# Cross-attention and a routed expert layer on one core: routing and row scatter moved into the attention block, the expert norm's weight and bias applied to the rows

## Chip, cores and metric

The kernel runs on one core of a Trainium2 chip (trn2). The metric is the device time of one execution in microseconds, here the median of three runs. A profile of one execution stands beside it. Its engines are TensorE (PE, its weight loads as PEld), VectorE (DVE), ScalarE (ACT), GpSimd (POOL) and SyncE (SP, which issues most of the DMAs).

## What is computed

There are 4 batches of 512 tokens of width 256, a context of 1024 tokens for each batch, and 16 heads of 64. Then comes a layer of 8 experts, of which every token takes two.

```python
x = x + xattn(layernorm(x), ctx_1024)      # layernorm with weight and bias again inside, on both sides
xf = layernorm(x)
logits = xf @ Wg                           # 256 -> 8
top_vals, top_idx = top_k(logits, 2);  gate = softmax(top_vals)
comb = einsum(one_hot(top_idx), gate) * alpha
for e in range(8):
    hdn = layernorm(xf) * ln_w[e] + ln_b[e]
    a = gelu(hdn @ fc1_w[e] + fc1_b[e])    # 256 -> 1024
    out = out + (a @ fc2_w[e] + fc2_b[e]) * comb[:, e:e + 1]
x = x + out
```

## The kernel before

The program has two blocks, and no engine starts the second before all engines have ended the first: at a block's end every engine waits on a barrier.

**Attention block** (lines 88 to 893). The order of all work is written out by hand. There are 4 batches `b`, in each 8 head pairs `m`, in each 8 units `j` (slots) of 128 context rows. In slot (m, j) PE does the scores of the unit three ahead, then the side work of that slot (`side`, from `ended_in`), then `values` of its own unit. ACT does `exp` and `hi` of coming units and its part of the side work, DVE does `clip`, `lo` and its part. Side work is the projection of the next pair (five chunks, `proj`), the transposes of the next batch's tokens (`turn`, at the slots in `TURN_AT`), the output projection (`out`), and for the batch before the gate: statistics, norm, transposes, logits. Every side item takes one of two PSUM banks in turn, and PE waits in `bank_free` until the item two before it has been read. POOL takes the square roots (`latents_root`, `context_root`, `gate_root`) in the order of its own list. Chunk 2 of the projection for the next batch's first pair stands in slot (7, 5) and waits until DVE has split all six turned pieces.

**Expert block** (lines 896 to 1411). First the routing of all 16 token tiles on DVE, in one chain: the best two experts, their shares, each row's rank among the rows of its expert (two kinds of small matmuls on PE), the place of each expert's run. Then POOL writes each token row, 265 numbers with its token number and shares, to both of its places in DRAM with 32 indirect DMAs (line 1061). Beside it run the weights: ACT and DVE split the 32 pieces of the 8 experts into fp16 high and low parts (`weights_hi`, `weights_lo`), the first layer's pieces scaled by the expert norm's weight; the pieces of experts 4 to 7 are loaded into buffers that earlier pieces leave (SP waits for `w_lo_done`). PE multiplies the first layer's weights with the norm's bias (`bias_sums`, line 1298).

Then 39 tiles of 128 sorted rows, two in each pass of `tile_loop`: SP loads a tile, PE transposes it (`turn`), ACT writes its fp16 high part (`x_hi`, one instruction), DVE the low part (`x_lo`), PE multiplies (`fc1`, 4 hidden chunks in each of two halves, laced with `fc2` of the tile before), ACT does four gelus for a half (line 1119), DVE splits the hidden values (`split`, lines 1239 and 1241), sums and scales the output (`y`, lines 1248 to 1256) and picks token numbers and shares of the coming tile (`pick_meta`, lines 1262 and 1263), POOL adds the rows to the result with an indirect DMA. Which expert owns a tile is read into a register of each engine (`owner_of`, line 1226, `value_load`).

Of the kernel before, what the change touches and what calls it, by code (L numbers as in the profile page):

```python
# [14 lines left out]
F32 = mybir.dt.float32  # L15
# [38 lines left out]
CLEARED = -(-TILES // B)  # L54
# [33 lines left out]
def attention_block(nc, A, T):  # L88

    with ExitStack() as ctx:  # L90
# [6 lines left out]
        x1, ident, vec_t, xf, logits = T["x1"], T["ident"], T["vec_t"], T["xf"], T["logits"]  # L97
# [29 lines left out]
        wg = sb("wg", [P, KD, E], F32)  # L127
        o_rec = sb("o_rec", [P, 2, NT], F32)
# [27 lines left out]
        rows_cleared, acc_cleared, blank_done, acc_set = sem("rows_cleared"), sem("acc_cleared"), sem("blank_done"), sem("acc_set")  # L156
# [15 lines left out]

        block = ctx.enter_context(nc.Block())
# [4 lines left out]
        TURN_AT = {(3, 3): 0, (3, 4): 1, (5, 1): 2, (6, 1): 3, (7, 3): 4, (7, 4): 5}  # L178
# [6 lines left out]
        def ended_in(b, m, j):  # L185
# [8 lines left out]
            if b > 0 and m == 4 and j in (3, 4):  # L194
                items.append(("gate", b - 1, j - 3))
            if b > 0 and m == 7 and j == 1:
                items.append(("logits", b - 1))
            if b > 0 and m in (1, 2) and j == 4:
                items.append(("out", b - 1, 1, m - 1))
            if m in (5, 6) and j == 4:  # L200
                items.append(("out", b, 0, m - 5))
            if b == LAST and m == 7 and j in (3, 5):
# [6 lines left out]
                      + [("gate", LAST, k) for k in range(KD)] + [("logits", LAST)])  # L209
# [6 lines left out]
        def emptied(item):  # L216
# [10 lines left out]
            if kind == "logits":  # L227
                return logits_done, at[0] + 1
            return y_added, out_no(*at) + 1

        @block.sync
        def _(sp):
# [3 lines left out]
            rows_v = T["rows"].rearrange("(b t p) d -> b p t d", b=B, p=P)  # L236
# [16 lines left out]
            sp.wait_ge(blank_done, 1)  # L253
            for b in range(B):
# [9 lines left out]
                sp.dma_start(rows_v[b], blank[:].unsqueeze(1).broadcast_to([P, CLEARED, ROW_W])).then_inc(rows_cleared, 16)  # L264
# [10 lines left out]
            sp.wait_ge(rows_cleared, B * 16)  # L275

        @block.gpsimd
        def _(pool):
# [16 lines left out]
            pool.dma_start(wg[:], A["L0_ffn_Wg"].rearrange("(k p) e -> p k e", p=P)).then_inc(wg_in, 16)  # L295

# [43 lines left out]

        @block.scalar
        def _(act):
            for view, row in ((A["L0_xattn_ln_l_w"].rearrange("(k p) -> k p", p=P), ROW_LW),
# [8 lines left out]
                act.dma_start(vec_rows[row:row + view.shape[0], :], view).then_inc(vec_in, 16)  # L352
            act.wait_ge(consts, 3)
# [58 lines left out]

            def side(b, m, j):
# [8 lines left out]
                if b > 0 and m == 4 and j in (3, 4):  # L422
                    gate_copy(b - 1, j - 3)

# [38 lines left out]
            for k in range(KD):  # L463
                gate_copy(LAST, k)
            act.wait_ge(acc_cleared, 16)

        @block.vector
        def _(dve):
# [119 lines left out]
            def gate_logits(b):  # L588
                dve.wait_ge(logits_ready, b + 1)
                dve.tensor_copy(logits[:, b * NT * E:(b + 1) * NT * E],  # L590
                                ps[:, bank_of("logits", b), 0:NT * E]).then_inc(logits_done, 1)

            def side(b, m, j):
# [8 lines left out]
                if b > 0 and m == 7 and j == 1:  # L602
                    gate_logits(b - 1)
                if b > 0 and m in (1, 2) and j == 4:
                    output(b - 1, 1, m - 1)
# [5 lines left out]
            def coming_norms(b, m, j):  # L611

                if m == 1:
                    if j < NT:
                        x_stat(b + 1, j)
                    if j == NT:
                        x_moment(b + 1)
                    if j >= 4:
                        ctx_stat(b + 1, j - 4)
                if m == 2:  # L620
                    if j < 4:
                        ctx_stat(b + 1, j + 4)
                    if j == 4:
                        ctx_moment(b + 1)
                if m == 3 and j >= 6:
# [828 lines left out]
```

## Time and profile before

| | |
|---|---|
| median of three runs | 1148.17 us (1148.13 to 1152.68) |
| profiled execution | 1146.2 us, span 1144.5 us |
| busy share of the span | PE 88%, DVE 80%, ACT 67%, POOL 15% |
| attention, up to its last `values` matmul | 0 to 774.5 us |
| end of attention: last output, gate and logits | 774.5 to 794.7 us |
| routing, weights, scatter | 795 to 872.7 us |
| expert tiles and the copy out | 872.7 to 1144.5 us |

The shares are means over stages with different limits. The granted clock of PE is 1.00 at 2.4 GHz and about 0.50 at 1.2 GHz.

### The profile page before, as it was taken

The numbers are of one execution on the slowest core, as the hardware profiler recorded it, in microseconds if no ns is written. First come the engines' busy times: TensorE is split into PE (matmuls) and PEld (weight loads), VectorE is DVE, ScalarE is ACT, GpSimd is POOL, SyncE is SP. The second block draws the span as 40 slices with busy tenths as digits, with TensorE's granted clock in tenths as the row PEclk, the third lists the DMA queues.
The fourth block names the chain that finished last, engine by engine and source line by source line (L and its number), as shares of the span: only waits on it lengthen the run. The fifth ranks groups of instructions, "written<-read, shape, count | busy, mean of one in ns | idle before, by whom it ended". The sixth has DMA issues, their size and how long they took to land. (4 is left out here: it accounts for less than half of the span.)

```text
span 1144.5 us, 33918 instructions
## 1 busy us (share of the span) xinstructions
PE 1008.6 (88%) x13359; PEld 711.8 (62%) x13360; DVE 920.8 (80%) x1675; ACT 771.1 (67%) x1156; POOL 173.0 (15%) x166
## 2 busy tenths in 40 slices
PE   2799999899999989999989999995974998999893
PEld 1365666566566656656656666675973766767672
DVE  4799988899999889999879989985951666666663
ACT  3799978798888788888779879872631343434341
POOL 3002000001200001110000010001682222222222
PEclk9999999999999999999999999995556999999997
DMA  6300000300000030000030000025561222222223
GB/s 209 108 2 2 3 2 2 105 2 2 21 2 2 2 104 2 21 2 2 2 100 25 2 21 2 2 76 202 193 216 58 38 42 42 42 42 37 46 38 92
DMA packets 39776, 54.66 MB, mean 48 GB/s; under 512 B 2872, under 2 KB 35632, under 8 KB 39504
## 3 DMA queue, kind: packets, MB, share of 16 engines
q1 hardware_dynamic: 31840, 42.18, 11.7%
q0 software_dynamic: 7232, 9.60, 5.2%
q8 instruction: 88, 1.44, 0.5%
q10 hardware_dynamic: 592, 1.24, 0.3%
q14 instruction: 24, 0.20, 0.1%
HBM read 35.90 MB, written 19.21 MB: 48 GB/s over the span
## 5 line engine op out<-in xcount | busy, mean ns | idle before, releaser
L395 ACT ACTIVATE space<-ps 128x1024 f32<-128x1024 f32 x256 | 262.3, 1025 | 97.3 <-PE ps L768 95.3
L539 DVE SCALAR_TENSOR_TENSOR space<-space 128x1024 f16<-128x1024 f16 x256 | 312.2, 1220 | 15.5 <-ACT space L402 14.2
L402 ACT ACTIVATE space<-space 128x1024 f16<-128x1024 f32 x256 | 269.9, 1055 | 4.5 <-DVE space L534 4.1
L785 PE MATMUL ps<-vals,space 128*128 128x65 f16 x2048 | 214.2, 195 | 3.5 <-DVE space L539 2.9
L787 PE MATMUL ps<-vals_lo,space 128*128 128x64 f16 x2048 | 214.0, 193 | 0.0
L789 PE MATMUL ps<-vals_s,space 128*128 128x65 f16 x2048 | 213.6, 195 | 0.0
L785 PEld LDWEIGHTS ps<-vals,space 128*128 128x128 f16 x2048 | 189.9, 98 | 25.8 <-issue 10.0
L787 PEld LDWEIGHTS ps<-vals_lo,space 128*128 128x128 f16 x2048 | 188.4, 99 | 12.2 <-issue 1.4
L534 DVE TENSOR_SCALAR space<-space 128x1024 f32<-128x1024 f32 x256 | 175.4, 685 | 23.6 <-ACT space L395 21.0
L1119 ACT ACTIVATE w_odd<-ps,b_now 128x128 f32<-128x128 f32 x312 | 88.9, 368 | 152.2 <-PE ps L1345 152.2
L789 PEld LDWEIGHTS ps<-vals_s,space 128*128 128x128 f16 x2048 | 188.4, 98 | 0.0
L768 PE MATMUL ps<-qrys,keys_hi 64*128 64x512 f16 x1024 | 155.8, 383 | 0.0
L1343 PE MATMUL ps<-xf,space 128*128 128x128 f16 x624 | 124.9, 222 | 21.9 <-issue 15.7
L1345 PE MATMUL ps<-xf,space 128*128 128x128 f16 x624 | 124.9, 223 | 0.0
L1344 PE MATMUL ps<-xf,space 128*128 128x128 f16 x624 | 124.3, 222 | 0.0
L1362 PE MATMUL ps<-w,w_odd 128*128 x312 | 119.1, 383 | 0.9 <-DVE w_odd L1241 0.9
L1343 PEld LDWEIGHTS ps<-xf,space 128*128 x624 | 61.4, 98 | 65.2 <-issue 37.3
L768 PE MATMUL ps<-qrys,keys_lo 64*128 64x512 f16 x512 | 97.3, 377 | 0.0
L1071 POOL DMA_INDIRECT acc<-xf,token_now x39 | 63.3, 1623 | 203.0 <-DVE xf L1256 199.8
L1364 PE MATMUL ps<-w,w_odd 128*128 x312 | 85.4, 274 | 0.0
L1239 DVE CAST w_odd<-w_odd 128x512 f16<-128x512 f32 x78 | 36.5, 468 | 60.8 <-ACT w_odd L1119 59.6
L1344 PEld LDWEIGHTS ps<-xf,space 128*128 x624 | 61.8, 99 | 3.2
(203 smaller groups left out, 1820.3 us busy)
## 6 DMA issues: line engine op xcount, KB each, us to landing
w_even<-in_L_ffn_fc_w SPq DMA_DIRECT2D x12, 512.0 KB, 4.5
w_odd<-in_L_ffn_fc_w SPq DMA_DIRECT2D x12, 512.0 KB, 5.6
rows_by_expert<-blank SPq DMA_DIRECT2D x4, 1325.0 KB, 11.4
xf<-rows_by_expert SPq DMA_DIRECT2D x39, 132.5 KB, 2.1
w_even<-in_ctx SPq DMA_DIRECT2D x4, 1024.0 KB, 6.7
space<-in_L_ffn_fc_w SPq DMA_DIRECT2D x8, 512.0 KB, 7.2
w_even<-in_x SPq DMA_DIRECT2D x4, 512.0 KB, 7.3
space<-in_L_xattn_Wkv SPq DMA_DIRECT2D x2, 1024.0 KB, 13.2
```

What stands on the lines that cost most here:

```text
L395: act.activation(expo[:, u % E_RING], ps[:, bank:bank + 2, :].rearrange("p a b -> p (a b)"), ACT.Exp, scale=DH ** -0.5, bias=math.log(LO_S ...
L402: act.activation(p_hi[:, u % P_RING], expo[:, u % E_RING], ACT.Copy, scale=1 / LO_SCALE).then_inc(hi_done, 1)
L534: dve.tensor_scalar(e, e, LO_SCALE * math.exp(CLIP), LO_SCALE * math.exp(-CLIP), ALU.min, ALU.max).then_inc(clip_done, 1)
L539: dve.scalar_tensor_tensor(out=p_lo[:, u % P_RING], in0=p_hi[:, u % P_RING], scalar=-LO_SCALE, in1=expo[:, u % E_RING], op0=ALU.mult, op1= ...
L768: ins = pe.matmul(ps[:, S_BANK + 2 * (u % 2) + h, :], k[rows, parity, t], qrys[rows, parity, part], start=i == 0, stop=i == len(terms) - 1)
L785: pe.matmul(o_ps(h, n, OW), p_hi[:, slot, w], vals[:, parity, st, h, 0:OW], start=st == 0 and n == 0, stop=False, skip_group_check=True)
L787: pe.matmul(o_ps(h, n, DH), p_hi[:, slot, w], vals_lo[:, parity, st, h], start=False, stop=False, skip_group_check=True)
L789: ins = pe.matmul(o_ps(h, n, OW), p_lo[:, slot, w], vals_s[:, parity, st, h, 0:OW], start=False, stop=st == ST - 1, skip_group_check=True)
L1343: pe.matmul(out, w_hi, xt_hi[:, parity, k], start=f == 0 and k == 0, stop=False, skip_group_check=True)
L1344: pe.matmul(out, w_hi, xt_lo[:, parity, k], start=False, stop=False, skip_group_check=True)
L1345: ins = pe.matmul(out, w_lo, xt_hi[:, parity, k], start=False, stop=k == KD - 1, skip_group_check=True)
L1362: pe.matmul(ps[:, Y_BANK + parity], hid_hi[:, parity, half, c], w, start=half == 0 and f == 0, stop=False, skip_group_check=True)
```

## The change

- Routing is done in the attention block, for one batch at a time (4 tiles of rows instead of 16), in slots of the next batch: `route_top` to `route_rows` on DVE, `gap_of` on ACT, `ranks` on PE. For the last batch the whole chain follows its logits. Each expert has a fixed region of 2048 rows in DRAM, and `filled` counts on from batch to batch, so a row's place is known without the later batches. POOL scatters each batch's rows at once (`scatter`, 8 indirect DMAs) and waits for all of them at the block's end.
- SP clears the regions with 8 DMAs for each batch, 17 MB in all instead of 5.
- The gate's steps, the turns of the next batch and the second half of the output projection stand in other slots; the turns at (7, 3) and (7, 4) now stand at (7, 1) and (7, 3).
- The expert block begins with a short chain that finds the owner of each tile and its first row (`rows_at`). The weights are scaled by a constant, `bias_sums` is gone, and `x_hi` applies the owner's norm weight and bias to the turned rows: two outputs (fp32 and fp16) for each of two halves of 128. DVE's `x_lo` then reads both from SBUF. `pick` copies the owner's 12 columns (fc1 bias, norm weight, norm bias) and stands at the head of each tile's work on DVE, where `pick_b1` (8 columns) stood behind `x_lo`.

```diff
-        TURN_AT = {(3, 3): 0, (3, 4): 1, (5, 1): 2, (6, 1): 3, (7, 3): 4, (7, 4): 5}
+        TURN_AT = {(4, 3): 0, (4, 4): 1, (5, 1): 2, (6, 1): 3, (7, 1): 4, (7, 3): 5}
...
-            if b > 0 and m == 7 and j == 1:
+            if b > 0 and m == 4 and j == 1:
                 items.append(("logits", b - 1))
-            if b > 0 and m in (1, 2) and j == 4:
-                items.append(("out", b - 1, 1, m - 1))
+            if b > 0 and m == 7 and j == 4:
+                items.append(("rank", b - 1))
+            if b > 0 and m in (0, 1) and j == 4:
+                items.append(("out", b - 1, 1, m))
...
+            def scatter(b):
+                pool.wait_ge(placed, b + 1)
+                pool.wait_ge(gate_const, 4)
+                pool.wait_ge(rows_cleared[b], E * 16)
+                for t in range(NT):
+                    for c in range(2):
+                        pool.indirect_dma_start(T["rows"], bass.IndirectOffsetOnAxis(ap=place_u[:, b, c, t:t + 1], axis=0),
+                                                xf[:, b * NT + t, :], None).then_inc(sorted_rows, 16)
...
+                if b > 0:
+                    gate_root(b - 1)
+                if b < LAST:
                     context_root(b + 1)
                 if b > 0:
-                    gate_root(b - 1)
+                    scatter(b - 1)
             gate_root(LAST)
+            scatter(LAST)
+            pool.wait_ge(sorted_rows, 2 * TT * 16)
...
+                if (m, j) == (5, 0):
+                    route_top(b - 1)
+                if (m, j) == (5, 1):
+                    route_index(b - 1)
...
+                if (m, j) == (7, 6):
+                    route_rows(b - 1)
...
             def x_hi(t, parity):
+
                 act.wait_ge(x_turned, t + 1)
-                act.activation(xt_hi[:, parity].rearrange("p k n -> p (k n)"), ps[:, X_BANK + parity, 0:KD * P],
-                               ACT.Copy).then_inc(x_hi_done, 1)
+                act.wait_ge(picked, t + 1 + FREE[picked])
+                for k in range(KD):
+                    for out in (x_whole, xt_hi):
+                        ins = act.activation(out[:, parity, k], ps[:, X_BANK + parity, k * P:(k + 1) * P], ACT.Identity,
+                                             scale=now[:, parity, KF + k:KF + k + 1],
+                                             bias=now[:, parity, KF + KD + k:KF + KD + k + 1])
+                ins.then_inc(x_hi_done, 1)
...
-            def pick_b1(t, parity):
-                dve.tensor_copy(b1_now[:, parity], b1_all[:, bass.ds(owner_of(t) * KF, KF)]).then_inc(b1_picked, 1)
+            def pick(t, parity):
+                dve.tensor_copy(now[:, parity], pick_all[:].rearrange("p e c -> p (e c)")[:, bass.ds(owner_of(t) * PICKED, PICKED)]
+                                ).then_inc(picked, 1)
...
                     t = 2 * i + parity
+                    if more >= 2 + parity:
+                        pick(t + 2, parity)
                     if more >= 1 + parity:
                         split(t + 1, 1 - parity, 0)
                     if more >= 2 + parity:
                         x_lo(t + 2, parity)
-                        pick_b1(t + 2, parity)
                     if more >= 1 + parity:
                         split(t + 1, 1 - parity, 1)
                     y(t, parity)
```

On POOL, at the end of the attention block, this stood before (the root of the last batch's gate; line 90 is the block's end):

```order
L300 TENSOR_TENSOR g_part<-g_mean_var,eps 128x4
L301 TENSOR_TENSOR g_root<-g_part,minus_half 128x4
L302 TENSOR_TENSOR g_part<-g_mean_var,g_root 128x4
L303 TENSOR_TENSOR g_part<-g_part,g_root 128x4
L304 TENSOR_TENSOR g_part<-g_part,eps 128x4
L305 TENSOR_TENSOR g_part<-g_part,minus_half 128x4
L306 TENSOR_TENSOR g_twice<-g_part,g_root 128x4
L90 UNCONDITIONAL_BRANCH
```

This stands there now (the first DMA row is the scatter of the batch before the last, the second that of the last):

```order
L366 DMA rows_by_expert<-xf,place_u 17280x265 x8
L331 TENSOR_TENSOR g_part<-g_mean_var,eps 128x4
L332 TENSOR_TENSOR g_root<-g_part,minus_half 128x4
L333 TENSOR_TENSOR g_part<-g_mean_var,g_root 128x4
L334 TENSOR_TENSOR g_part<-g_part,g_root 128x4
L335 TENSOR_TENSOR g_part<-g_part,eps 128x4
L336 TENSOR_TENSOR g_part<-g_part,minus_half 128x4
L337 TENSOR_TENSOR g_twice<-g_part,g_root 128x4
L366 DMA rows_by_expert<-xf,place_u 17280x265 x8
```

The last batch's root thus stands behind one scatter and ahead of another.

On DVE, in the second tile of a pass of the loop, from `pick_meta` of one tile to `split` of the next, before:

```order
L1263 COPY mix_next<-xf 128x1
L1237 ISA
L1238 REGISTER_ALU
L1239 CAST w_odd<-w_odd 128x512
L1241 TENSOR_TENSOR w_odd<-w_odd 128x512
```

The same place now (the load of `owner` into a register with what belongs to it, then the copy of the 12 columns):

```order
L1361 COPY mix_next<-xf 128x1
L1324 ISA
L1324 TENSOR_LOAD owner
L1324 ISA x2
L1327 ISA
L1327 COPY now<-pick_all 128x12
L1335 ISA
L1336 REGISTER_ALU
L1337 CAST w_odd<-w_odd 128x512
L1339 TENSOR_TENSOR w_odd<-w_odd 128x512
```

The pick has come between the picking of shares and the split. On ACT, in a tile of the same loop, between the gelus of the two halves, this stood before (line 1119 is gelu, 1109 `x_hi`):

```order
L1119 ACTIVATE w_odd<-ps,b_now 128x128 x4
L1109 ACTIVATE xf<-ps 128x256
L1119 ACTIVATE w_odd<-ps,b_now 128x128 x12
```

This stands there now (1253 is gelu, 1243 `x_hi`):

```order
L1243 ACTIVATE x_whole<-ps,now 128x128
L1243 ACTIVATE xf<-ps,now 128x128
L1243 ACTIVATE x_whole<-ps,now 128x128
L1243 ACTIVATE xf<-ps,now 128x128
L1249 REGISTER_ALU
L1253 ACTIVATE w_odd<-ps,now 128x128 x4
```

One instruction has become four, and the gelus of the second half stand behind them.

## Rows read from the trace of the kernel before

**Rows 1.** Stretch, length; busy us (count) of PE, PEld, DVE, ACT, POOL; clock; DMA.

```profile
795.00:872.00 77.00, 57.11 (x292) 56.64 (x292) 49.04 (x115) 34.88 (x36) 49.69 (x39) 0.50 0.55 183
950.00:1015.00 65.00, 59.43 (x670) 45.17 (x667) 43.80 (x123) 25.71 (x91) 16.26 (x10) 1.00 0.27 41
```

**Rows 2.** The same view, one batch, from boundary to boundary.

```profile
219.95:408.04 188.09, 177.81 (x2624) 118.81 (x2625) 172.59 (x271) 157.03 (x192) 15.68 (x19) 0.98 0.07 20
```

**Rows 3.** Timeline at a batch boundary: start, us, engine, line, work [idle before, releaser].

```profile
219.95 2.18 PE L726 MATMUL ps<-space,w_odd 128*128 128x512 f16 x6 [3.55 <-DVE space L514]
```

**Rows 4.** Busy time and granted clock behind that boundary.

```profile
219.00:225.00 6.00, 5.05 (x47) 3.01 (x48) 3.20 (x5) 2.10 (x4) 1.35 (x1) 0.72 0.96 298
```

**Rows 5.** Timeline of POOL and DVE at the end of attention.

```profile
783.12 0.20 POOL L300 TENSOR_TENSOR g_part<-g_mean_var,eps 128x4 f32<-128x4 f32 x1 [100.80 <-DVE g_mean_var L573]
786.70 1.38 DVE L580 TENSOR_SCALAR xn<-x,g_mean_var,g_root 128x256 f32<-128x256 f32 x4 [3.66 <-POOL g_twice L306]
794.54 0.19 DVE L590 COPY logits<-ps 128x32 f32<-128x32 f32 x1 [5.17 <-PE ps L847]
```

**Rows 6.** Timeline of DVE in the routing chain.

```profile
806.26 0.17 DVE L1202 TENSOR_TENSOR run_start<-run_end,tiles_f 128x8 f32<-128x8 f32 x1
806.47 0.17 DVE L1203 TENSOR_SCALAR run_start<-run_start 128x8 f32<-128x8 f32 x1
```

**Rows 7.** Timeline of POOL and SP, the scatter's first, slowest, last DMA; the next load.

```profile
809.38 1.11 POOL L1061 DMA_INDIRECT rows_by_expert<-xf,place_u  x1 [12.97 <-DVE place_u L1210]
831.95 4.36 POOL L1061 DMA_INDIRECT rows_by_expert<-xf,place_u  x1 [0.30 <-issue]
866.27 0.96 POOL L1061 DMA_INDIRECT rows_by_expert<-xf,place_u  x1 [0.30 <-issue]
868.83 0.82 SPq L1021 DMA_DIRECT2D xf<-rows_by_expert  x2
```

**Rows 8.** Timeline around the weights, and the first expert matmul.

```profile
795.44 0.17 DVE L1161 TENSOR_SCALAR lnw_all<-vec_t 128x16 f32<-128x16 f32 x1 [0.71 <-PEq L90]
826.07 2.47 DVE L1158 SCALAR_TENSOR_TENSOR space<-w_even,lnw_all,space 128x1024 f16<-128x1024 f32 x2
846.20 1.06 ACT L1098 ACTIVATE w<-w_odd 128x1024 f16<-128x1024 f32 x1 [1.30 <-DMA w_odd<-in_L_ffn_fc_w]
847.27 1.28 ACT L1123 ACT_TABLE_LOAD   x1
872.68 0.29 PE L1343 MATMUL ps<-xf,space 128*128 128x128 f16 x1 [0.52 <-DVE xf L1233]
```

**Rows 9.** Timeline of DVE in the tile loop, and before it (the last two).

```profile
1019.33 0.15 DVE L1263 COPY mix_next<-xf 128x1 f32 x1
1032.19 0.15 DVE L1263 COPY mix_next<-xf 128x1 f32 x1
...
872.90 0.15 DVE L1263 COPY mix_next<-xf 128x1 f32 x1
873.65 0.17 DVE L1229 COPY b_now<-b_all 128x8 f32 x1 [0.60 <-issue]
```

**Rows 10.** Timeline of ACT: gelus of a half; activations with scale and bias from columns.

```profile
1027.69 1.14 ACT L1119 ACTIVATE w_odd<-ps,b_now 128x128 f32<-128x128 f32 x4 [1.42 <-PE ps L1345]
...
206.37 0.59 ACT L380 ACTIVATE qrys<-ps 128x512 f16<-128x512 f32 x1
...
214.19 0.77 ACT L372 ACTIVATE affine<-ps,vec_t 128x512 f32<-128x512 f32 x1
214.85 0.78 ACT L372 ACTIVATE space<-ps,vec_t 128x512 f16<-128x512 f32 x1
215.51 1.03 ACT L395 ACTIVATE space<-ps 128x1024 f32<-128x1024 f32 x1
...
11.02 2.07 ACT L359 ACTIVATE w_even<-w_even,x_shift,x_twice 128x256 f32<-128x256 f32 x4 [5.19 <-POOL x_shift L312]
```

**Rows 11.** Waits in the loop (890 to 1110 us): us in total, times, longest.

```profile
ACT w_odd L1119 <- PE ps L1345: 132.0, 68, 3.3
```

More of the change, by code:

```diff
@@ L208, in attention_block @@
         last_items = ([("attn", PAIRS - 1)] + [("out", LAST, OUT_TAIL, q) for q in range(2)]
-                      + [("gate", LAST, k) for k in range(KD)] + [("logits", LAST)])
+                      + [("gate", LAST, k) for k in range(KD)] + [("logits", LAST), ("rank", LAST)])
         ITEMS = first_items + slot_items + last_items
@@ L228, in emptied @@
                 return logits_done, at[0] + 1
+            if kind == "rank":
+                return ranks_read, at[0] + 1
             return y_added, out_no(*at) + 1
@@ new lines, in route_top, with route_index, route_gap @@
+            def route_top(b):
+                dve.wait_ge(logits_done, b + 1)
+                for t in range(NT):
+                    ins = dve.max(top[:, t, :], logits[:, t, :])
+                link(ins)
+            def route_index(b):
+                for t in range(NT):
+                    ins = dve.max_index(top_at[:, t, :], top[:, t, :], logits[:, t, :])
+                link(ins)
+            def route_gap(b):
+                dve.tensor_tensor(gap[:], top[:, :, 1], top[:, :, 0], ALU.subtract).then_inc(gap_done, 1)
+                link(dve.tensor_copy(top_no[:], top_at[:]))
@@ new lines, in route_place, with route_rows @@
+            def route_place(b):
+                dve.wait_ge(ranks_ready, b + 1)
+                ranks = ps[:, bank_of("rank", b), 0:NT * E].rearrange("p (t e) -> p t e", e=E)
+                link(dve.tensor_tensor(place[:], ranks, filled[:].unsqueeze(1).broadcast_to(wide), ALU.add))
+                ins = dve.tensor_tensor(filled[:], filled[:], ps[:, bank_of("rank", b), NT * E:(NT + 1) * E], ALU.add)
+                ins.then_inc(ranks_read, 1)
+            def route_rows(b):
+                for c in range(2):
+                    link(dve.tensor_tensor(mix[:], chosen[:, c], place[:], ALU.mult))
+                    link(dve.tensor_reduce(place_f[:, c], mix[:], AX.X, ALU.add))
+                dve.tensor_copy(place_u[:, b], place_f[:]).then_inc(placed, 1)
@@ L701, in _ @@
             gate_logits(LAST)
+            route_top(LAST)
+            route_index(LAST)
+            route_gap(LAST)
+            route_chosen(LAST)
+            route_both(LAST)
+            route_share(LAST)
+            route_mix(LAST)
+            route_place(LAST)
+            route_rows(LAST)
         @block.tensor
@@ L1119, in gelu @@
                     ins = act.activation(hid[:, half, c], ps[:, H_BANKS[parity][half], c], ACT.Gelu_apprx_tanh,
-                                         bias=b1_now[:, parity, half * 4 + f:half * 4 + f + 1], scale=1 / F_SCALE)
+                                         bias=now[:, parity, half * 4 + f:half * 4 + f + 1], scale=1 / F_SCALE)
                 ins.then_inc(gelu_done, 1)
-            act.activation(gap_exp[:], gap[:], ACT.Gelu_apprx_tanh)
+            act.activation(owner_e[:], tile_no[:], ACT.Gelu_apprx_tanh)
             x_hi(0, 0)
@@ L1265, in _ @@
             for t in range(2):
-                pick_b1(t, t)
+                pick(t, t)
+            for t in range(2):
                 x_lo(t, t)
```

380 lines of the change are left out of this document (191 added, 189 removed).

## The prediction, made before the change was run

> **What bounds the kernel now.** I read the times by stage first, then the timeline of each engine where stages meet, last the waits in the tile loop.
>
> The attention block is shared by PE and DVE. From one batch boundary to the next, 188.09 us, PE is busy 177.81 and DVE 172.59 [rows 2]. Of the 10 us that PE stands still, 3.55 lie at the boundary itself: chunk 2 of the next pair's projection waits for the split of the last turned piece, and its six matmuls then take 2.18 us [rows 3], since the granted clock is 0.72 on average in the six microseconds around, between the levels 2.4 and 1.2 GHz, after that idling [rows 4]. There are three such boundaries.
>
> Between attention and the tiles nothing is bound by arithmetic. From 795 to 872 us the chain is routing on DVE, then 32 indirect DMAs on POOL, which begin at 809.38 and end at 867.23 [rows 7]. The weights are ready long before: the last piece's high part is written at 847.26 [rows 8]. The first expert matmul starts at 872.68 [rows 8].
>
> In the tile loop two tiles take 12.86 us (1032.19 less 1019.33 [rows 9]) and PE is busy 59.43 of 65 us [rows 1]. ACT waits 132 us for PE [rows 11]: the loop is bound by PE, ACT has slack. So one should watch what a longer ACT step does to the engine beside it.
>
> **The change part by part.** I count in the profiled execution's own time, 1146.2 us.
>
> **Attention, -7.** The last turn stands at (7, 3) instead of (7, 4), one slot (2 to 3 us) earlier ahead of the chunk that waits. That removes 2.0 to 3.55 us of each wait, and the low clock with it: 6 us times 0.28 is 1.7 us [rows 3, 4]. I take 3.7 a boundary, 11 for three. Against it stand three batches of routing on DVE of about 5 us each (worked out below), 15 us. They fall into slots of pairs 5 to 7, where DVE has room: it idles 15.5 us in a batch [rows 2], but with 5 more and a batch 3.7 shorter it is busy 177.6 of 184. I charge 1 us a batch, 3 in all, and 1 for the rank matmuls and the bank waits of displaced items. -7; bounds -13 (the whole wait goes, routing is hidden) and 0 (DVE becomes the bound and eats it). The 17 MB of clearing runs on SP's queue behind the loads that each batch needs and is asked for a batch later: nothing, and if it were late only POOL's scatter would wait.
>
> **End of attention, +4.5.** `gate_root(LAST)` stands on POOL behind the scatter of the batch before, whose places are ready only in slot (7, 6), about 775. An indirect DMA costs 0.96 us plus 0.30 between two where DVE idles, and starts 0.9 us after its places [rows 7]. Eight from 776 on end near 787 with a little hindrance, while the root was begun at 783.12 and its user started at 786.70 [rows 5]. So 3.8 us, and 0.7 for `route_rows`, which stands ahead of the last pair's output on DVE. DVE's norm, the transposes and the logits are queued behind this root. Bound below: 3; above see the third rival.
>
> **Routing of the last batch, +17.4.** It now stands whole ahead of the barrier. A small linked DVE step takes 0.21 us from start to start [rows 6]. 4 top-8 searches and 4 index searches (1.1 us together, an estimate) and some 19 steps make 5.1 us from logits to places. Then 0.9 us to the first DMA, 8 times 1.26 less the last 0.30, and 1.6 from the last DMA's end to its landing (867.23 to 868.83 [rows 7]): 12.3. The barrier costs what it did, 0.7 us [rows 8]. With the 4.5 the expert block starts 21.9 later, its first DVE step at 817.3 instead of 795.44.
>
> **Weights.** DVE has constants of POOL to wait for and 17 small steps, 5.4 us in all, so `weights_lo` begins at 822.7 and goes on without the break that routing made. Piece 17, the 16th behind the first, ended at 827.35 before, counting its 1.28 us from 826.07; at 1.19 us a piece [rows 8] it now ends at 822.7 + 17 x 1.19 = 842.9. This end frees the first buffer of the last eight pieces. Before, the last of these had landed 18.85 us later, when ACT took it up at 846.20 [rows 8]; so now at 861.8. Then ACT's high part 1.06, the table load 1.28 and its first use 0.22, the new `x_hi` 1.5 (below), `x_lo` and its signals 0.6: first matmul at 866.5, 6 us earlier than 872.68. Were DVE the bound and not the loads, 3.4 us earlier still; -2 is the other end, for a slower scatter. The 128 bias matmuls that go were hidden behind the scatter. The 24 other scatter DMAs are hidden in attention, where POOL is busy 15.68 us of a batch [rows 2].
>
> **The tile loop, +20.** Here a new circle arises. `x_hi` needs `pick`. `pick` stands on DVE behind `pick_meta`, this behind `y`, this behind the split of the second half, which needs ACT's gelus, and ACT's next gelus of a second half stand behind `x_hi`. Step by step: from the end of the four gelus (1027.69 + 1.14 = 1028.83 [rows 10]) to the start of the last copy of `pick_meta` at 1032.19 [rows 9], 3.36 us; in the other tile of a pass I take 0.1 less. From that copy to a picked copy behind a register load, 0.75, and the copy 0.17 (872.90 and 873.65 [rows 9]). Signal 0.05. `x_hi`, four activations. Then four gelus, 1.14 less 0.11 of overlap. Without `x_hi` that is 5.36 a tile.
>
> No row has `x_hi`'s shape. The same operation on 512 columns of PSUM takes 0.78 us, and the next starts 0.66 later [rows 10]. Plain copies from PSUM take 0.59 us for 512 columns and 1.03 for 1024 [rows 10], 0.85 ns a column; 384 columns fewer leave 0.45 and 0.33, so four take 0.45 + 3 x 0.33 = 1.44 or, with some 0.02 more between each two, 1.5: I put 1.51. Below, four gelus of just this width take 1.14; above, four of twice the width and from SBUF take 2.07 [rows 10]. The Trainium skill, in "ScalarE: Activation LUTs", What ACT_TABLE_LOAD costs, gives an activation a fixed 186 ns, 93 ns for each scale or bias taken from a column, and a like overlap. By an estimate from it, `x_hi` would take 1.64 us, and the sum would be 5 us higher. The rows bear the rule out in kind (four gelus with one such operand in 1.14 us, a little under my four with two) and come out lower; I keep 1.51.
>
> Two tiles are then 2 x 6.87, less 0.1, plus 0.2 for the branch and an instruction more: 13.85 us or so against 12.86. DVE's low part and PE's next tile fit in: `x_lo` ends 0.5 us after `x_hi`, and PE's half is ready for gelu about 0.3 us before ACT is free. 1.0 us for each of 19 passes, and 1 for the ends: 20. With 1.14 it would be 5.5, with 2.07 some 41.
>
> Sum: 1146.2 - 7 - 6 + 20 = 1153.2. The median of the runs lies 2.0 above the profiled execution, so **1155 us**, 0.6% slower than 1148.17. What this measurement can tell from no change I set at 0.5%, 5.7 us.
>
> **The rivals.**
>
> **The loop stays PE's (faster).** If DVE's sequencer reads the owner ahead and `x_hi` costs what gelu does, the circle is about 6.5 us a tile and PE keeps the beat. For it: ACT has 132 us of slack in the loop [rows 11], and the register load for `y` is partly hidden today. Against it: the read stands behind `pick_meta` in DVE's list, and 0.75 was measured for just this pair. It decides at about 6.43 us a tile, 0.44 below my circle. At 5 to 6 us for the loop: 1148.2 - 13 + 5.5 = 1140.5.
>
> **DVE takes the gain of attention back.** With 177.6 of 184 us filled, the linked steps of routing may delay `lo`, on which `values` waits. Then attention gives 0: 1155 + 7 = 1162. For it: PE waits for DVE in most of the waits of that block. Against it: PE is three units ahead with scores.
>
> **POOL is kept off while DVE works.** Beside the weights' low parts an indirect DMA took up to 4.36 us instead of 0.96 [rows 7]. If all eight ahead of the last root took that, they would end at 776 + 8 x 4.66 = 813, and the root would be late by 30 instead of 3.8: 1155 + 26 = 1181. Against it: DVE is mostly idle there. The Trainium skill, in "SBUF — State Buffer", SBUF: two separate sides, says that DVE and GpSimd share a pair of ports under an exclusive lock, for DVE's operations with two SBUF inputs too; by that rule the slow DMAs are those beside line 1158, and the trace agrees, 4.36 against 0.96 us, though weight loads ran in the same stretch.
>
> **How the numbers follow.** The forecast case, the circle with part of attention's gain, has 0.50 and spans 1147 to 1163. The first rival has 0.20, the second 0.17, the third 0.08; 0.05 is for what I have not seen. The range 1140 to 1168 leaves out the third rival and about half of the first. Faster by over 0.5% (below 1142.4): most of the first rival, 0.18. Within 0.5%: the rest of it and about two fifths of the forecast case, 0.26. Slower (above 1153.9): 0.56.
>
> **What would show it.** A beat of two tiles near 13.9 us, with DVE idle ahead of the picked copy and ACT waiting in `x_hi` for it rather than for PE; four activations of about 1.5 us; PE idling about 1 us in every tile; the first expert matmul 13 us earlier than 872.68 (6 and 7); no wait of over 1 us at chunk 2 of a boundary; the last root behind eight indirect DMAs. A beat of 13.2 or less makes me wrong to the fast side, DVE full and PE waiting for DVE in pairs 5 to 7 to the slow side.

## The result, and the profile after

The changed kernel takes 1158.06 us (median of 7 runs, 1156.7 to 1160.57) where the kernel before takes 1151.09 (7 runs in turn with it, 1148.13 to 1154.5). The ratio is 1.0068, 95% interval 1.0047 to 1.0089: slower by 0.5 to 0.9%. The prediction was 1155 against 1148.17, a ratio of 1.0059. The profiled execution took 1157.4 us, its span is 1155.6.

| stretch of the profiled execution, us | before | change, predicted | change, measured |
|---|---|---|---|
| first to last `values` matmul | 724.8 | -7 | 723.5 (-1.3) |
| to the last batch's logits on DVE | 20.2 | +4.5 | 22.5 (+2.3) |
| to DVE's first step in the expert block | 0.9 | +17.4 | 20.2 (+19.3) |
| to the first expert matmul | 77.2 | -28.0 | 43.6 (-33.6) |
| to the end of the span | 271.8 | +20 | 296.6 (+24.8) |

**Attention.** The view of busy time by stretches, of the kernel before, for five of the eight pairs of the second batch (pairs 0, 2, 3, 4 and 7; from one `o_rec` of DVE to the next; columns as in [rows 1]):

```profile
229.59:249.29 19.70, 19.70 (x312) 12.80 (x312) 19.09 (x27) 18.23 (x23) 0.00 (x0) 1.00 0.01 2
271.60:294.02 22.42, 22.42 (x336) 15.15 (x335) 22.20 (x42) 20.33 (x27) 3.05 (x2) 1.00 0.07 25
294.02:318.80 24.78, 22.32 (x320) 14.55 (x318) 23.10 (x42) 20.57 (x26) 5.47 (x7) 0.93 0.01 3
318.80:339.82 21.02, 20.71 (x320) 13.73 (x319) 20.98 (x33) 19.30 (x25) 0.00 (x0) 1.00 0.01 2
388.80:417.73 28.93, 24.31 (x336) 16.31 (x335) 21.47 (x31) 20.57 (x26) 2.35 (x1) 0.94 0.34 102
```

The same pairs of the changed kernel:

```profile
225.88:247.86 21.98, 21.50 (x329) 14.74 (x329) 19.98 (x29) 17.77 (x22) 0.00 (x0) 1.00 0.51 117
270.41:292.97 22.56, 21.47 (x322) 13.31 (x316) 22.53 (x42) 21.09 (x28) 6.54 (x7) 1.00 0.01 2
292.97:314.81 21.84, 19.62 (x312) 13.16 (x312) 21.81 (x43) 18.83 (x23) 3.65 (x2) 1.00 0.01 3
314.81:341.21 26.40, 24.19 (x336) 15.73 (x334) 22.60 (x36) 20.31 (x26) 0.00 (x0) 0.94 0.01 2
390.36:413.87 23.51, 21.59 (x332) 14.00 (x330) 21.90 (x37) 20.75 (x26) 0.21 (x1) 1.00 0.50 139
```

Pair 7, the one with the boundary, falls from 28.9 to 23.5 us, pair 3 from 24.8 to 21.8. But pair 0, which now carries an item of the output projection, grows by 2.3, and pair 4, which now carries the logits and two turns, by 5.4. Pair 2 lost its output item, yet is no shorter: DVE is busy 22.53 of its 22.56 us, PE only 21.47. The sum of the eight pairs is 188.1 before and 188.0 after. The boundary wait itself went as forecast, from 3.55 to 0.83 us [rows 3], at the full clock; the new long wait is in pair 4, ahead of the logits (timeline of PE in the changed kernel, the boundary and pair 4):

```profile
216.54 1.46 PE L871 MATMUL ps<-space,w_odd 128*128 128x512 f16 x6 [0.83 <-DVE space L567]
320.40 1.95 PE L992 MATMUL ps<-wg,xf_t 128*128 128x8 f32 x16 [1.69 <-DVE qrys L527]
```

**From attention to the tiles.** The timeline of POOL, then of DVE, in the changed kernel (answers to [rows 5, 7, 8]):

```profile
783.83 0.21 POOL L331 TENSOR_TENSOR g_part<-g_mean_var,eps 128x4 f32<-128x4 f32 x1
800.38 1.04 POOL L366 DMA_INDIRECT rows_by_expert<-xf,place_u  x1 [13.03 <-DVE place_u L709]
809.32 0.96 POOL L366 DMA_INDIRECT rows_by_expert<-xf,place_u  x1 [0.30 <-issue]
```

```profile
787.47 1.38 DVE L633 TENSOR_SCALAR xn<-x,g_mean_var,g_root 128x256 f32<-128x256 f32 x4 [5.51 <-POOL g_twice L337]
795.30 0.19 DVE L643 COPY logits<-ps 128x32 f32<-128x32 f32 x1 [5.16 <-PE ps L992]
799.92 0.17 DVE L709 CAST place_u<-place_f 128x8 uint32<-128x8 f32 x1
815.46 0.41 DVE L1296 COPY pick_all<-vec_t 128x64 f32<-128x64 f32 x3 [15.36 <-PEq L92]
```

The last root starts right behind the eighth indirect DMA, the last batch's routing takes 4.8 us (795.30 to 800.09), the scatter begins 0.3 us later, and DVE stands 15.36 us at the barrier. The first expert matmul starts at 859.09, 13.6 us earlier than before [rows 8].

**The loop.** Timeline of DVE, then of ACT, in the changed kernel, over two tiles:

```profile
1004.56 0.15 DVE L1361 COPY mix_next<-xf 128x1 f32 x1
1005.40 0.17 DVE L1327 COPY now<-pick_all 128x12 f32 x1 [0.69 <-issue]
1011.40 0.15 DVE L1361 COPY mix_next<-xf 128x1 f32 x1
1012.53 0.27 DVE L1327 COPY now<-pick_all 128x12 f32 x1 [0.98 <-issue]
1018.72 0.15 DVE L1361 COPY mix_next<-xf 128x1 f32 x1
```

```profile
1005.61 0.46 ACT L1243 ACTIVATE x_whole<-ps,now 128x128 f32<-128x128 f32 x1 [0.89 <-DVE now L1327]
1006.65 0.46 ACT L1243 ACTIVATE xf<-ps,now 128x128 f16<-128x128 f32 x1
1006.99 1.15 ACT L1253 ACTIVATE w_odd<-ps,now 128x128 f32<-128x128 f32 x4
1012.83 0.46 ACT L1243 ACTIVATE x_whole<-ps,now 128x128 f32<-128x128 f32 x1 [1.04 <-DVE now L1327]
```

Two tiles take 14.16 us (1018.72 less 1004.56) instead of 12.86 [rows 9]. The circle can be read off: gelu of a second half at 1006.99, split, `y`, the shares picked at 1011.40, the register load and the loop's branch, the picked columns at 1012.53, `x_hi` at 1012.83, gelu of the next second half at 1014.21. ACT waits in `x_hi` for `now`, not for PE. In the view of waits (890 to 1110 us) the first line is the wait of [rows 11], fallen from 132.0 us. PE's waits for `x_lo`, which follows `x_hi`, have grown (4 of them, 4.2 us in all, before), and the last two lines are new:

```profile
ACT w_odd L1253 <- PE ps L1417: 77.4, 32, 2.6
PE ps L1415 <- DVE xf L1332: 37.6, 31, 1.4
ACT x_whole L1243 <- DVE now L1327: 30.6, 31, 1.2
DVE now L1327 <- issue: 25.7, 31, 1.0
```

### The profile page after: what moved, and what is told of

Same layout as the page of the kernel before. It is cut to its first block and busy times, and to the rows that moved or that the text cites. A ratio compares the mean times of both kernels' runs of the same rounds, so it can differ in the third digit from the quotient of the medians.

```text
span 1155.6 us, 33817 instructions
## 1 busy us (share of the span) xinstructions
PE 950.6 (82%) x13103; PEld 653.7 (57%) x13104; DVE 937.2 (81%) x1740; ACT 813.9 (70%) x1276; POOL 167.1 (14%) x167
## 5 line engine op out<-in xcount | busy, mean ns | idle before, releaser
L587 DVE TENSOR_SCALAR space<-space 128x1024 f32<-128x1024 f32 x256 | 178.4, 697 | 23.4 <-ACT space L441 21.1
L1253 ACT ACTIVATE w_odd<-ps,now 128x128 f32<-128x128 f32 x312 | 89.3, 378 | 98.0 <-PE ps L1417 98.0
L1415 PEld LDWEIGHTS ps<-xf,space 128*128 x624 | 61.4, 98 | 92.8 <-issue 64.9
L1209 POOL DMA_INDIRECT acc<-xf,token_now x39 | 60.8, 1560 | 267.8 <-DVE xf L1354 264.9
L366 POOL DMA_INDIRECT rows_by_expert<-xf,place_u x32 | 36.8, 1150 | 360.6 <-DVE place_u L709 352.1
## 6 DMA issues: line engine op xcount, KB each, us to landing
rows_by_expert<-blank SPq DMA_DIRECT2D x32, 530.0 KB, 12.7
```

The source lines that it names most:

```text
L587: dve.tensor_scalar(e, e, LO_SCALE * math.exp(CLIP), LO_SCALE * math.exp(-CLIP), ALU.min, ALU.max).then_inc(clip_done, 1)
L1253: ins = act.activation(hid[:, half, c], ps[:, H_BANKS[parity][half], c], ACT.Gelu_apprx_tanh, bias=now[:, parity, half * 4 + f:half * 4 + ...
L1415: pe.matmul(out, w_hi, xt_hi[:, parity, k], start=f == 0 and k == 0, stop=False, skip_group_check=True)
```

## The experiments

All edits are on the changed kernel unless it is said otherwise. Pairs and stretches are read in one profile of each kernel.

### The loop: the copy earlier

```diff
+            pick(2, 0)
...
-                    if more >= 2 + parity:
-                        pick(t + 2, parity)
...
                         split(t + 1, 1 - parity, 1)
+                    if more >= 3:
+                        pick(t + 3, 1 - parity)
                     y(t, parity)
```

> The change with one edit: the copy of a tile's 12 columns stands on DVE ahead of y and pick_meta of the tile before instead of behind them. Theory (the circle through y, pick_meta, pick and x_hi sets the beat of the loop, 14.17 us for two tiles in the change): the wait of x_hi for the copied columns goes, PE sets the beat again, 12.9 to 13.1 us for two tiles, and the time falls by some 20 us, to 1134 to 1140. Rival (ACT's four activations or DVE's total work fill the beat, wherever the copy stands): the beat stays at 13.9 to 14.2 and the time within 3 us of 1158.

1138.5 us (4 runs), ratio to before 0.9877 (0.9841 to 0.9914). Timeline of DVE, four tiles apart, with the picked copy now ahead of `y`:

```profile
1007.16 0.17 DVE L1327 COPY now<-pick_all 128x12 f32 x1
1010.04 0.15 DVE L1361 COPY mix_next<-xf 128x1 f32 x1
...
1036.08 0.15 DVE L1361 COPY mix_next<-xf 128x1 f32 x1
```

(1036.08 - 1010.04) / 2 = 13.02 us for two tiles. The same instructions, one of them elsewhere, and nearly all of the loss in the loop is gone (12.86 before): the theory holds, the rival falls.

### The loop: a longer step of ACT

```diff
-                    for out in (x_whole, xt_hi):
+                    for out in (x_spare, x_spare_h, x_whole, xt_hi):
```

> The change with each of x_hi's four activations issued a second time into a spare tile, so x_hi takes about 2.9 us instead of 1.5; nothing else differs. Theory (x_hi lies on the circle): each tile is longer by the whole 1.38 us, the beat of two tiles 14.17 + 2.76 = 16.9 us, the time about 1158 + 53 = 1211. Rival (ACT's waits for PE in the loop, 98 us in all, take it up): a beat under 14.8 and a time under 1170.

1211.89 us (one run). Timeline of DVE, two tiles apart:

```profile
1007.46 0.15 DVE L1363 COPY mix_next<-xf 128x1 f32 x1
...
1024.53 0.15 DVE L1363 COPY mix_next<-xf 128x1 f32 x1
```

17.07 us for two tiles, where 16.9 was expected. The longer `x_hi` lengthens the beat in full, though ACT still waits 76.1 us for PE ahead of its gelus (890 to 1110 us): an engine with slack holds the loop, because one of its steps lies on a circle. Whether it is the same circle in both tiles is not shown. `x_hi` waits for `now` in one tile of two only (13 times in that stretch), in the other it follows gelus that wait up to 3.9 us for PE; and the granted clock is 0.50 for 3.4 us of each pass, where the change keeps 1.00 through the loop.

### Ahead of the tiles: the root first

```diff
-                if b > 0:
+                if 0 < b < LAST:
                     scatter(b - 1)
             gate_root(LAST)
+            scatter(LAST - 1)
```

> The change with the last batch's root on POOL ahead of the scatter of the batch before. Theory (the eight indirect DMAs ahead of the root delay it by the 1.9 us from the moments, 781.95, to its start at 783.83): the root starts at about 782.0, the first expert matmul comes about 1.9 us earlier, at 857.2. Rival (the eight DMAs now run beside DVE's norm and slow down, at up to 4.4 us each, and push the last scatter back): the last scatter starts after 803 and the first expert matmul is no earlier than 859.

1155.0 us (one run). Timeline of POOL:

```profile
782.45 0.20 POOL L331 TENSOR_TENSOR g_part<-g_mean_var,eps 128x4 f32<-128x4 f32 x1 [125.17 <-DVE g_mean_var L627]
795.41 0.96 POOL L366 DMA_INDIRECT rows_by_expert<-xf,place_u  x1 [0.30 <-issue]
```

From the last `values` matmul to the first expert matmul it is 84.2 us (773.71 to 857.89) instead of 86.3: 2.1 us, all of what the queue cost. The first two of the eight DMAs run beside DVE's norm and take 1.04 and 0.96 us; the rival falls.

### Ahead of the tiles: the last scatter behind the barrier

```diff
-            scatter(LAST)
-            pool.wait_ge(sorted_rows, 2 * TT * 16)
+            pool.wait_ge(rows_cleared[LAST], E * 16)
+            pool.wait_ge(sorted_rows, 2 * LAST * NT * 16)
...
+            for t in range(NT):
+                for c in range(2):
+                    pool.indirect_dma_start(...).then_inc(last_sorted, 16)
...
             sp.wait_ge(owners_done, 3)
+            sp.wait_ge(last_sorted, 2 * NT * 16)
```

> The change with the scatter of the last batch alone moved behind the barrier: POOL issues its eight DMAs at the head of the expert block, beside the splitting of the weights, and SP waits for them ahead of the first tile load. Theory (the scatter ahead of the barrier holds up the weights, which set the first expert matmul): DVE begins the expert block at about 801 instead of 815.46, the last weight piece lands 13 to 15 us earlier, the first expert matmul at 844 to 847 instead of 859.1 and the time falls by 12 to 15 us. Rival (beside DVE's low parts the eight DMAs take up to 4.4 us each, or slow the weight loads): the rows are in place only at 845 or later, and the first matmul comes no more than 6 us earlier.

1143.45 us (one run). Timeline of DVE, POOL and PE:

```profile
802.26 0.40 DVE L1302 COPY pick_all<-vec_t 128x64 f32<-128x64 f32 x3 [0.70 <-PEq L92]
807.04 2.35 DVE L1298 SCALAR_TENSOR_TENSOR space<-w_even,space 128x1024 f16<-128x1024 f32 x2
809.39 1.97 POOL L1205 DMA_INDIRECT rows_by_expert<-xf,place_u  x1 [0.30 <-issue]
813.93 1.97 POOL L1205 DMA_INDIRECT rows_by_expert<-xf,place_u  x1 [0.30 <-issue]
846.30 0.28 PE L1421 MATMUL ps<-xf,space 128*128 128x128 f16 x1 [3.09 <-DVE xf L1338]
```

From the last logits (796.77) to the first expert matmul it is 49.5 us instead of 63.8: 14.3 less. The scatter is done at 815.9, twenty microseconds ahead of the first tile load at 835.86, although three of its DMAs took 1.97 us beside the weights' low parts.

### Attention: the turns of the change in the kernel before

```diff
-        TURN_AT = {(3, 3): 0, (3, 4): 1, (5, 1): 2, (6, 1): 3, (7, 3): 4, (7, 4): 5}
+        TURN_AT = {(3, 3): 0, (3, 4): 1, (5, 1): 2, (6, 1): 3, (7, 1): 4, (7, 3): 5}
```

> The kernel before with one edit: its last two turns at (7, 1) and (7, 3) as in the change, the rest untouched, logits still at (7, 1). Counted is the stretch from the first to the last values matmul, 724.8 us before. Theory (the boundary wait of 3.55 us and the low clock behind it go, three times 3.5 us, and the turn at (7, 1) waits 1.1 us or a little more): 717 to 718 and the time 6 to 7 us less than before. Rival (the moved turn, beside logits and the last pair's transposes in one slot, costs what the boundary gives back): 722 to 725.

1142.21 us (10 runs), ratio to before 0.9931 (0.9904 to 0.9959), 5 to 11 us less than 1150.53. But its profile shows 723.6 us for the stretch, only 1.2 less, so by the stretch the rival is right: with a turn ahead of them in the same slot, the logits at (7, 1) wait 1.68 us instead of 1.07, and the pair of the second boundary takes 30.9 us. The time and the stretch do not say the same; a second profile of the kernel before shows how far one profile can be trusted.

### The kernel before, once more

> The kernel before, unchanged, for a second profile: how far the stretch from the first to the last values matmul (724.7 us in the first profile), the start of the first expert matmul behind it (98.4) and the beat of two tiles (12.86) differ between two executions. If one profile is a fair reading, they agree within 0.7, 1.5 and 0.03 us.

1154.38 us. They don't agree: the stretch is 731.0 instead of 724.8, and all of the difference lies in pair 7 of the second and the third batch, 32.0 us each instead of 28.9 (all other pairs agree within 0.1). The eight microseconds that begin 0.75 us behind the start of the second batch's logits, busy time and clock, in the first profile of before, then in the second:

```profile
394.80:402.80 8.00, 8.00 (x115) 5.50 (x115) 5.22 (x8) 4.93 (x7) 0.00 (x0) 1.00 0.01 2
```

```profile
395.66:403.66 8.00, 8.00 (x73) 5.09 (x74) 3.93 (x6) 2.65 (x4) 0.00 (x0) 0.57 0.01 2
```

The same work behind the same wait (1.07 and 1.08 us), once at 2.4 GHz and once mostly at 1.2. So the stretch of the turns alone, 723.6, is 1.2 or 7.4 us less, by which profile it is held against, and that of the change, 723.5, 1.3 or 7.5. From the last `values` matmul to the first expert matmul the two profiles give 98.3 and 100.7 us, and the kernel with the moved turns, whose code there is the same, 94.7. The 32 indirect DMAs take 57.9, 60.5 and 54.9 us in the three, with two, four and none of some 4.36 us among them. The runs of before lie between 1142 and 1155 us, and these two readings have the size of that spread; which of them made a given run long is not shown. The beat is some 12.87 in all three.

### Attention: no turn at (7, 1)

```diff
-        TURN_AT = {(4, 3): 0, (4, 4): 1, (5, 1): 2, (6, 1): 3, (7, 1): 4, (7, 3): 5}
+        TURN_AT = {(2, 4): 0, (4, 3): 1, (4, 4): 2, (5, 1): 3, (6, 1): 4, (7, 3): 5}
```

> The change with the turns in other slots: none at (7, 1), the first at (2, 4), the others one place on, the last still at (7, 3). Counted is the stretch from the first to the last values matmul, 723.4 us in the change and 724.8 before. Theory (a side item at j = 1 makes PE wait 1.1 to 1.2 us for its bank, and the turn moved to (7, 1) adds one to each of three batches): three such waits go, the stretch is 3 to 3.6 us shorter, near 720. Rival (DVE, with routing in its slots, sets the pace, so that PE's waits only move): the stretch stays at 722.5 to 724 and the j = 1 wait turns up elsewhere.

1152.89 us (10 runs), ratio to before 1.0029 (1.0000 to 1.0057), an interval that overlaps the change's. The stretch is 719.0 us, 4.5 less. Pair 7 of the second batch, 23.51 us in the change:

```profile
389.77:411.26 21.49, 20.86 (x328) 13.58 (x326) 21.00 (x35) 19.32 (x24) 0.21 (x1) 1.00 0.53 159
```

The item at j = 1 costs 2.0 us a batch, more than the 1.2 of its wait; 0.6 comes back in pair 2. The theory holds.

### Attention: without the routing of three batches

This kernel leaves out the routing and the scatter of batches 0 to 2, on all engines.

```diff
-                if (m, j) == (5, 0):
-                    route_top(b - 1)
...
-            dve.tensor_copy(filled[:], region[:])
+            dve.tensor_scalar(filled[:], region[:], 3.0 * P, None, ALU.add)
```

> The change without the routing of batches 0 to 2 in the slots: their DVE steps, the exponential on ACT, the rank matmuls and the scatters are left out, and the counts of the experts start as if 384 rows of each were placed; only the last batch is routed. Counted is the stretch from the first to the last values matmul, 723.4 us in the change. Theory (routing in the slots is what took back the gain of the boundaries, 8 to 9 us): the stretch falls to 715 to 717. Rival (the other moved items, logits and turns at j = 1 and the second half of the output projection, took it back): the stretch is no shorter than 721.

1149.0 us (one run). The stretch is 722.2 us, 1.3 less than in the change. Pair 4, which the routing doesn't touch, and pairs 5 to 7 of the second batch:

```profile
314.80:341.16 26.36, 24.15 (x336) 16.02 (x334) 22.59 (x36) 20.21 (x26) 0.00 (x0) 0.94 0.01 2
341.16:365.47 24.31, 22.89 (x340) 15.54 (x338) 20.94 (x30) 19.98 (x25) 0.00 (x0) 1.00 0.01 2
365.47:389.79 24.32, 23.04 (x340) 15.56 (x340) 21.28 (x29) 19.35 (x24) 0.00 (x0) 1.00 0.01 2
389.79:413.99 24.20, 22.08 (x327) 14.03 (x326) 22.82 (x30) 21.13 (x27) 2.36 (x1) 1.00 0.51 151
```

My theory fell: routing in the slots is nearly free, 1.3 us where 8 to 9 were put. The moved items took the gain back, as the rival says.

### Attention: DVE's norms spread out

```diff
-                if m == 2:
-                    ctx_stat(b + 1, j)
+                if m == 0 and j >= 4:
+                    ctx_stat(b + 1, j - 4)
+                if m == 2 and j < 4:
+                    ctx_stat(b + 1, j + 4)
...
-                if m == 3 and j >= 4:
-                    ctx_norm(b + 1, j - 4)
-                if m == 4 and j < 4:
-                    ctx_norm(b + 1, j + 4)
+                if m == 4:
+                    ctx_norm(b + 1, j)
```

> The change with DVE's statistics and norms of the coming batch spread over other slots: four of the eight context statistics in pair 0 instead of pair 2, and the first four context norms in pair 4 instead of pair 3. Theory (in pairs 2 and 3 of the change DVE is full, 22.53 of 22.56 and 21.81 of 21.84 us in the second batch, where PE is busy only 21.47 and 19.62, so the time that the items gave back there is not PE's to gain): pair 2 falls to about 21.5 and pair 3 to about 20.3 us in the second and third batch, pairs 0 and 4 stay, and the stretch from the first to the last values matmul is 5 to 7 us shorter than 723.5. Rival (the pairs are bound by PE and its bank waits as before): pairs 0 or 4 grow by what pairs 2 and 3 lose, and the stretch stays at 722 to 725.

1162.85 us (4 runs), ratio to before 1.0090 (1.0061 to 1.0120); the stretch is 729.2 us. Pairs 2, 3 and 4 of the second batch:

```profile
272.40:294.00 21.60, 21.04 (x320) 13.18 (x315) 21.57 (x40) 20.60 (x28) 6.89 (x9) 1.00 0.01 3
294.00:315.21 21.21, 19.71 (x312) 13.17 (x312) 20.72 (x39) 18.77 (x24) 3.65 (x2) 1.00 0.01 2
315.21:342.29 27.08, 25.48 (x343) 16.11 (x342) 23.24 (x37) 21.12 (x27) 0.00 (x0) 0.94 0.01 2
```

Pair 2 falls by 1.0 and pair 3 by 0.6, so DVE did hold them, but pair 4 grows by 0.7 here and by 2.3 in the third batch, and other pairs by up to 1.6. A miss: to even out DVE alone loses.

### Four edits together

The copy ahead of `y`, the root first, the last scatter behind the barrier, no turn at (7, 1).

> The change with four edits at once: pick ahead of y, the last root ahead of the scatter of the batch before, the last batch's scatter behind the barrier, no turn at (7, 1). If they add up as measured one by one (about 20, 1.6 and 13.7 us, and 3 for the turns), the time is near 1158 - 38 = 1120, 2.6% less than before. If they overlap (the scatter of the batch before ends later and pushes into the end of the block, or the weights load limits the start), it is 1122 to 1130.

1120.12 us (6 runs), ratio to before 0.9724 (0.9684 to 0.9763). It is the 38 us of the expectation, though not from all four: from the first expert matmul to the end it is 273.7 us instead of 296.6, from the last `values` matmul to the first expert matmul 71.7 instead of 86.3, but the stretch is 722.7, where the turns alone gave 719.0. In the third and fourth batch the low clock behind the logits lasts 6.8 us here instead of 3.4, and pair 4 takes 27.7 and 25.9 us instead of 26.3 and 24.3.

### The same with DVE's norms spread out

> The four edits of the earlier joint kernel (pick ahead of y, the last root first, the last scatter behind the barrier, no turn at (7, 1)) and the evened DVE work together. If the last adds to the others: 1120 less 5 to 7, so 1113 to 1115 us, 3.2% less than before. If the pairs change places as the bound: 1117 to 1121.

1126.28 us (6 runs), ratio 0.9780 (0.9751 to 0.9810): slower than without it, as on the changed kernel; pair 4 of the second batch takes 29.7 us. Neither line of the expectation holds.

### The same four, with the logits behind no bank wait

```diff
-            if b > 0 and m == 4 and j == 1:
+            if b > 0 and m == 4 and j == 3:
                 items.append(("logits", b - 1))
...
-        TURN_AT = {(2, 4): 0, (4, 3): 1, (4, 4): 2, (5, 1): 3, (6, 1): 4, (7, 3): 5}
+        TURN_AT = {(2, 4): 0, (4, 4): 1, (5, 1): 2, (6, 1): 3, (7, 1): 4, (7, 3): 5}
```

> The joint kernel of four edits (1120 us) with the logits of the batch before at (4, 3) instead of (4, 1), so behind no bank that DVE has still to read, and the turns one place on, at (2, 4), (4, 4), (5, 1), (6, 1), (7, 1), (7, 3). Counted is pair 4 in the second to fourth batch: 26.2, 27.7 and 25.9 us in the joint kernel, where the granted clock is 0.50 for some 4 us behind the logits. Theory (PE's wait of 1.7 us ahead of the logits and what follows it there bring the low clock): the clock stays at 1.00 and pair 4 falls to 22 to 24 us; pair 7 grows by about 2 (a turn at (7, 1) again) in the second and third batch; the time is 1114 to 1119. Rival (the 32 matmuls of 8 columns bring the low clock wherever they stand): it is 0.50 behind them again, pair 4 takes 25 or more, and the time is 1121 to 1125.

1113.32 us (6 runs), ratio to before 0.9694 (0.9664 to 0.9723): 3% faster than before, the shortest time of all. The interval overlaps that of the four edits; the profiles tell the two apart, 713.4 against 722.7 us for the stretch. Pair 4 of the second batch in the kernel of four edits, then here, and the logits on PE's timeline here, with no wait ahead of them (1.68 us in the kernel of four edits):

```profile
315.62:341.79 26.17, 24.23 (x336) 15.92 (x334) 22.59 (x37) 20.10 (x26) 0.00 (x0) 0.93 0.01 2
```

```profile
315.99:337.96 21.97, 21.76 (x331) 14.96 (x328) 21.63 (x36) 18.79 (x24) 0.00 (x0) 1.00 0.01 2
```

```profile
324.45 1.95 PE L993 MATMUL ps<-wg,xf_t 128*128 128x8 f32 x16
```

4.2 us less, with the same 16 matmuls of 8 columns in the trace (the expectation's 32 is too many) and the clock at 1.00. PE idles 1.7 us less and is busy 2.5 less, by the clock and by one turn that now stands in pair 7, which grows by 2.0. The theory holds: it is the wait in front of them, not they alone. The time fell less than the stretch: the beat of this profile is 13.0 to 13.4 us instead of 13.0, and DVE's `y` waits 14.3 us for POOL (890 to 1110 us), which the edit does not touch; why stays open.

## Why the prediction was right

**The tile loop.** Right in mechanism, a little small: +20 forecast, +24.8 measured. The four activations take 1.50 us from the first's start to the last's end (1005.61 to 1007.11), as put at 1.51; the price of 1.64 us estimated from the Trainium skill ("ScalarE: Activation LUTs", What ACT_TABLE_LOAD costs) was 0.14 too high, and the measurement decides. The mis-sized term is the way from `pick_meta` to the picked columns: 0.75 in every tile and 0.2 a pass for the branch were put; it is 0.84 in one tile and 1.13 in the other (1004.56 to 1005.40, 1011.40 to 1012.53). The beat came to 14.16 instead of 13.85, 0.3 for each of 19 passes, 5.9 us. The first rival, PE keeping the beat, needed a circle 0.44 us shorter than the forecast one; moving the copy shows what it would have given (its sum, 1148.2 - 13 + 5.5, is 1140.7, not 1140.5).

**Ahead of the tiles.** Here the forecast was half the size: -6 put, -12.0 measured (-14.4 and -8.4 against the other two profiles with the code of before in this part). The first expert matmul came out right, -13 forecast and -13.6 measured, because attention missed by as much the other way. The mis-sized term is the weights. Their low parts begin 4.6 us behind DVE's first step (5.4 put), and the last piece is in place 15.0 us after the first of the last eight buffers is free, where 18.85 was taken from a stretch with the scatter beside it; no run separates the cause of that difference. SP's load into that buffer and ACT's step on the last piece, in the changed kernel:

```profile
839.49 1.48 SPq L85 DMA_DIRECT2D w_even<-in_L_ffn_fc_w  x2
854.50 1.06 ACT L1231 ACTIVATE w<-w_odd 128x1024 f16<-128x1024 f32 x1 [0.37 <-DMA w_odd<-in_L_ffn_fc_w]
```

The end of attention cost 2.3 instead of 4.5: the eight DMAs end 11.0 us behind the last `values` matmul (772.80 to 783.81), where 12.7 had been put (774.34 to 787); putting the root first shows that 2.1 of it are POOL's queue. The scatter ahead of the barrier cost more: from the last DMA's end (810.28) to DVE's release 5.2 us, where 2.3 had been put.

**Attention.** Here a step failed: "1 for the rank matmuls and the bank waits of displaced items". The boundary gave a little less than forecast: pair 7 of the first batch, which has no logits, takes 25.8 us before, 24.4 in the change and 22.4 without the turn at (7, 1), which costs 0.7 in pair 2 instead, so 2.8 us less where 3.7 had been put. (In the second batch pair 7 falls by 5.4, of which the moved logits are a part.) The charge of 3 us for routing was even too high (1.3 by the kernel without it). But displaced items cost some 6 us net (three times 2.8, less 1.3 that was gained, less 1.3 of routing; 8 by the 11 of the forecast), after what they freed where they left: the logits at (4, 1) behind a bank wait of 1.69 us (1.07 in the last batch) and the low clock behind it; the turn at (7, 1), 2.0 a batch; the output item in pair 0, where PE had been busy 19.70 of 19.70 us. What those items gave back in pair 2 could not be used, and in pair 3 only in part, since DVE is full there. So -7 became -1.3. With the logits behind no wait (in the last experiment) the stretch is 11.4 us shorter than before, so the gain was there to be had. The second rival named the right size (0) and the wrong cause. All this is counted against the first profile of the kernel before, as the forecast was, in which the logits keep the full clock; against the second, in which they do not, the change gains 7.5 us in this stretch. How large the miss is in most executions stays open.

**The sum.** The loop's +4.8, attention's +5.7, and the -6 or so between them make the profiled execution 1157.4 instead of 1153.2. Attention's miss and the faster weights cancel, so the loop was forecast by its mechanism, and that the total came out as near was luck.

What also stays open: why the same wait of 1.07 us is followed by the low clock in one execution of the kernel before and not in another.

## What to carry to other kernels

When a step on an engine with slack gets an input that is made late in another engine's round, follow the round once: if it closes, a longer step lengthens every round (two steps of 1.4 us more, 2.9 us on two tiles), and moving the copy ahead of work that does not need to come first breaks it at no cost (20 us here). Work moved into a stage pays where the stage has room on the engine that ends it there, pair by pair; the mean busy share does not show that. Work that stands ahead of an all-engine barrier delays the engines that don't need it: the last eight scatter DMAs cost 14 us there and nothing behind it.

## What the runs showed of the hardware that was not expected

- Behind a wait of PE of 1.67 to 1.69 us and the 16 small matmuls of the logits, the granted clock went from 1.00 to 0.50 for 3.4 or 6.8 us, in all 18 cases of nine profiles. Behind a wait of 1.07 or 1.08 us it did so in 15 of 18: in the changed kernel, but in the kernel before in one profile of two. With no wait ahead of them the same matmuls stay at 1.00.
- Beside DVE's low parts the indirect DMAs start 2.27 us apart (809.39, 811.66, 813.93), just two of DVE's instructions of 1.135 us. The Trainium skill ("SBUF — State Buffer", SBUF: two separate sides) says that DVE, in operations with two SBUF inputs, and GpSimd hold a pair of ports one at a time; the trace agrees, 1.97 against 0.96 us, and no run here separates that from the weight loads that run beside.
- A register load and a dependent copy on DVE cost 0.84 us from the copy ahead, 1.13 across the loop's branch.
